# Wider gate matmuls and full selector rows in a fused GRU, quantized MLP and expert kernel

### What is the reference?

```python
def cell(h, x):                      # 256 steps, one after another
    i_r, i_z, i_n = split(x @ W_ih + b_ih)
    h_r, h_z, h_n = split(h @ W_hh + b_hh)
    r, z = sigmoid(i_r + h_r), sigmoid(i_z + h_z)
    n = tanh(i_n + r * h_n)
    return (1 - z) * n + z * h

x = x + bitlinear(gated(bitlinear(gru(x))))          # "attn" in the kernel
y = conv4(x, cond)
scores = softmax(y @ gate_w.T)
topk_w, topk_ids = top_k(scores, 6)                  # weights normed to sum 1
out = sum_e combine[:, e, None] * (silu(y @ w1_e.T) * (y @ w3_e.T)) @ w2_e.T
out = x + out + shared_expert(y)
```

### Which lines change?

The matmuls of the r and z gates stream 16 columns instead of 4: the state is repeated four times, and the sums go to four places of the bank, 128 columns apart, of which the first is read. The n gate is as before. The selector and its operand go from 48 rows to 128, the added ones zero. The product with the token's weight is no longer one VectorE instruction that reads the bank: ScalarE copies the half bank to SBUF (`cs`), and GpSimd multiplies. In the plan the product then takes none of VectorE's room in a slot, and the next selector matmul waits for the copy rather than the product.

```diff
@@ -31,6 +31,7 @@
 BLOCK = 2 * P
 BLOCKS = TILES // 2
 RING = 16
+WIDTH = 512 // (RING * NC * NB)
 KK = 4
 HALO = NB * (KK - 1)
 
...
@@ -90,7 +91,7 @@
 
 
     never = 10 ** 6
-    pe, at = {}, {name: {} for name in ("u", "o", "c", "sig", "t", "t2", "a", "split", "result")}
+    pe, at = {}, {name: {} for name in ("u", "o", "c", "cs", "sig", "t", "t2", "a", "split", "result")}
     done = lambda name, c, t: c < 0 or at[name].get(c, never) < t
     gu = [Piece("gu", c, part) for c in range(CHUNKS) for part in range(12)]
     outs = [Piece("o", c, part) for c in range(CHUNKS) for part in range(3)]
...
@@ -104,7 +105,7 @@
         credit += (FAT if is_fat(t) else PACE if t < T else TAIL_PACE) - attn_columns(t)
         if pairs and done("u", pairs[0], t - 1) and t > BLOCK_AT[pairs[0] // NF] + R_CT:
             c = pairs[0]
-            if c % NF == NSH or done("a", c - 1, t):
+            if c % NF == NSH or done("cs", c - 1, t):
                 todo.append(Piece("c", pairs.pop(0), 0))
                 at["c"][c] = at["c"][c + 1] = t
                 credit -= 512
...
@@ -143,10 +144,15 @@
         c = queue["sig"][0] if queue["sig"] else None
         if c is not None and done("u", c, t) and done("split", c - 3, t):
             at["sig"][queue["sig"].pop(0)] = t
+        c = queue["a"][0] if queue["a"] else None
+        if c is not None and done("c", c, t + 1) and (c % NF == NSH or done("a", c - 1, t)):
+            at["cs"].setdefault(c, t)
+        if c is not None and done("t2", c, t) and done("cs", c, t + 1):
+            at["a"][queue["a"].pop(0)] = t
         room = (4 if is_fat(t) else 2 if t < T else 3) - min(1, attn_vector(t))
         while room > 0:
-            ready = [(c, name) for name, after in (("a", "t2"), ("t2", "t"), ("t", "sig")) for c in queue[name][:1]
-                     if done(after, c, t + 1) and (name != "a" or done("c", c, t + 1))]
+            ready = [(c, name) for name, after in (("t2", "t"), ("t", "sig")) for c in queue[name][:1]
+                     if done(after, c, t + 1)]
             if not ready:
                 break
             c, name = ready[0]
...
@@ -192,7 +198,7 @@
         whh_hi, whh_lo = sb("whh_hi", [P, NC, 768], F16), sb("whh_lo", [P, NC, 768], F16)
         tg, td = sb("tg", [P, NC, 2 * FF], BF16), sb("td", [P, FC, D], BF16)
         identf, identb = sb("identf", [P, P], F32), sb("identb", [P, P], BF16)
-        selb = sb("selb", [48, ROWS], BF16)
+        selb = sb("selb", [P, ROWS], BF16)
         ng_b, nd_b = sb("ng_b", [P, D], F32), sb("nd_b", [P, FF], F32)
         cond = sb("cond", [P, NC, NB], F32)
         gw = sb("gw", [P, NC, E], F32)
...
@@ -224,11 +230,12 @@
         tap = sb("tap", [P, NC, P], F32)
 
         xc_hi = sb("xc_hi", [P, 2, NC, BLOCK], F32R)
-        cT = sb("cT", [48, BLOCK], BF16)
-        c3 = sb("c3", [P, 2, 3 * E], BF16)
+        cT = sb("cT", [P, BLOCK], BF16)
+        c3 = sb("c3", [P, 2, P], BF16)
         rt = sb("rt", [P, 8, 2, E + 2], F32)
         rs = sb("rs", [P, 8, 2], F32)
         m8 = sb("m8", [P, 2, 8], F32)
+        cs = sb("cs", [P, BLOCK], F32)
 
 
         base = nc.sbuf_base if not callable(nc.sbuf_base) else nc.sbuf_base()
...
@@ -295,7 +302,7 @@
             down_pe x1_dve x1T_pe x1T_act conv_tap conv_sum conv_last halo_act xhi_act xlo_pool
             xt_in0 xt_in1 sm_link r_link
             r_log r_max r_d r_sig r_e r_inv r_sum r_isum r_p r_m8 r_m8set r_rep r_chosen r_csum r_guard r_icsum r_c r_c3 r_cT r_cT_act
-            m_g m_u m_c m_sig m_t m_t2 m_a m_hi m_lo m_o y_done y_out""".split()
+            m_g m_u m_c m_cs m_sig m_t m_t2 m_a m_hi m_lo m_o y_done y_out""".split()
         S = {n: sem(n) for n in names}
         block = ctx.enter_context(nc.Block())
 
...
@@ -444,34 +451,37 @@
                 project(0, m6)
             e.wait_ge(S["whh_split"], 1)
 
-            def gate(out_of, g, wts, part):
-
+            def wide(sums, slot, c):
+
+                o = NC * NB * slot + NB * c
+                return sums[:, :].rearrange("p (w r) -> p w r", w=WIDTH)[:, :, o:o + NB]
+
+            def gate(sums, slot, g, wts, part):
                 for c in range(NC):
                     for k in range(NC):
                         for wt in wts:
-                            mm = e.matmul(out_of(c), wt[:, k, g * D + c * P:g * D + (c + 1) * P],
-                                          h16[:, part, 12 * k + 2:12 * k + 12:3],
+                            mm = e.matmul(wide(sums, slot, c), wt[:, k, g * D + c * P:g * D + (c + 1) * P],
+                                          h16[:, part, 12 * k + 2:12 * k + 12:3].rearrange("p (w b) -> p w b", w=1).broadcast_to([P, WIDTH, NB]),
                                           start=False, stop=False, skip_group_check=True)
                 return mm
 
+            def candidate(out_of, wt, parts):
+                for c in range(NC):
+                    for k in range(NC):
+                        mm = e.matmul(out_of(c), wt[:, k, 2 * D + c * P:2 * D + (c + 1) * P],
+                                      h16[:, parts, 12 * k + 2:12 * k + 12:3], start=False, stop=False, skip_group_check=True)
+                return mm
+
             def gru(n):
                 slot = n % RING
-                r_of, z_of = lambda c: R[:, slot, c, :], lambda c: Z[:, slot, c, :]
                 e.wait_ge(S["h_hi"], n + 1)
-                gate(r_of, 0, (whh_hi, whh_lo), 0)
-                gate(lambda c: N[:, slot, c, :, 0], 2, (whh_lo,), 0)
+                gate(bR, slot, 0, (whh_hi, whh_lo), 0)
+                candidate(lambda c: N[:, slot, c, :, 0], whh_lo, 0)
                 e.wait_ge(S["h_lo"], n + 1)
-                gate(r_of, 0, (whh_hi,), 1).then_inc(S["r_ready"], 1)
-                for c in range(NC):
-                    for k in range(NC):
-
-                        mm = e.matmul(N[:, slot, c, :, 0:2].rearrange("p b e -> p e b"),
-                                      whh_hi[:, k, 2 * D + c * P:2 * D + (c + 1) * P],
-                                      h16[:, :, 12 * k + 2:12 * k + 12:3],
-                                      start=False, stop=False, skip_group_check=True)
-                mm.then_inc(S["n_ready"], 1)
-                gate(z_of, 1, (whh_hi, whh_lo), 0)
-                gate(z_of, 1, (whh_hi,), 1).then_inc(S["z_ready"], 1)
+                gate(bR, slot, 0, (whh_hi,), 1).then_inc(S["r_ready"], 1)
+                candidate(lambda c: N[:, slot, c, :, 0:2].rearrange("p b e -> p e b"), whh_hi, slice(0, 2)).then_inc(S["n_ready"], 1)
+                gate(bZ, slot, 1, (whh_hi, whh_lo), 0)
+                gate(bZ, slot, 1, (whh_hi,), 1).then_inc(S["z_ready"], 1)
 
             def burst():
 
...
@@ -541,7 +551,7 @@
                     if B < BLOCKS - 1:
                         e.wait_ge(S["hw_dve"], 2 * B + 3)
                     for t in range(2):
-                        mm = e.transpose(bA16[0:48, t * P:(t + 1) * P], c3[:, t, :], identb[:, :])
+                        mm = e.transpose(bA16[:, t * P:(t + 1) * P], c3[:, t, :], identb[:, :])
                     mm.then_inc(S["r_cT"], 1)
 
             def experts(piece):
...
@@ -566,7 +576,7 @@
                     if j == NSH:
                         e.wait_ge(S["r_cT_act"], B + 1)
                     if routed(c) > 0:
-                        e.wait_ge(S["m_a"], routed(c))
+                        e.wait_ge(S["m_cs"], routed(c))
                     for d in range(2):
                         mm = e.matmul(bC[:, 256 * d:256 * d + 256], selb[:, (j + d - NSH) * P:(j + d - NSH + 1) * P], cT[:, :],
                                       start=True, stop=True)
...
@@ -705,9 +715,15 @@
                     e.wait_ge(S["r_cT"], B + 1)
                     if B > 0:
                         e.wait_ge(S["m_c"], NR // 2 * B)
-                    e.activation(cT[:, :], bA16[0:48, 0:BLOCK], ACT.Copy).then_inc(S["r_cT_act"], 1)
+                    e.activation(cT[:, :], bA16[:, 0:BLOCK], ACT.Copy).then_inc(S["r_cT_act"], 1)
 
             def experts(t):
+                for c in chunks_at(t, "cs"):
+                    d = (c % NF - NSH) % 2
+                    if routed(c) > 0:
+                        e.wait_ge(S["m_a"], routed(c))
+                    e.wait_ge(S["m_c"], routed(c) // 2 + 1)
+                    e.activation(cs[:, :], bC[:, 256 * d:256 * d + 256], ACT.Copy).then_inc(S["m_cs"], 1)
                 for c in chunks_at(t, "split"):
                     if c > 1:
                         e.wait_ge(S["m_o"], c - 1)
...
@@ -1001,11 +1017,6 @@
                 for c in chunks_at(t, "t2"):
                     e.wait_ge(S["m_t"], c + 1)
                     e.tensor_tensor(act[:, c % 3, :], bM[c % 2][:, 256:512], act[:, c % 3, :], ALU.mult).then_inc(S["m_t2"], 1)
-                for c in chunks_at(t, "a"):
-                    d = (c % NF - NSH) % 2
-                    e.wait_ge(S["m_c"], routed(c) // 2 + 1)
-                    e.wait_ge(S["m_t2"], c + 1)
```

(9 more changed lines are left out.)

### Where does the old version spend its time?

The page is one execution under the profiler, slowest core; times in us unless marked ns, Lnnn a source line. Parts: engine busy times, 40 slices in busy tenths (PEclk is TensorE's granted clock), DMA queues, the critical chain, the costliest instruction groups (busy, mean ns, idle before and its releaser), DMA issues.

```text
span 735.0 us, 25485 instructions
## 1 busy us (share of the span) xinstructions
PE 685.8 (93%) x10540; PEld 619.3 (84%) x10540; DVE 405.7 (55%) x1705; ACT 260.7 (35%) x1177; POOL 258.6 (35%) x458
## 2 busy tenths in 40 slices
PE   7999966567999999999999999999999999989997
PEld 5888855455799999989999989989999989879996
DVE  4676565664477644544555544554455544466554
ACT  4455464454244323323233222323222332333332
POOL 0243277666132442342221342134221224344332
PEclk9555555555899855555555555555555555999999
DMA  9143233221000100000000000000000000000000
GB/s 304 57 145 115 77 102 108 73 75 52 2 3 3 32 2 2 2 30 3 16 2 3 31 2 2 2 2 30 2 3 24 2 2 3 1 1 16 1 2 14
DMA packets 12644, 24.80 MB, mean 34 GB/s; under 512 B 1984, under 2 KB 5184, under 8 KB 12400
## 3 DMA queue, kind: packets, MB, share of 16 engines
q1 hardware_dynamic: 12096, 22.38, 9.5%
q10 hardware_dynamic: 432, 0.79, 0.3%
HBM read 19.37 MB, written 3.80 MB: 32 GB/s over the span
## 4 chain that ended last, share of the span: by engine, by line
PE 85%; DVE 6%; ACT 3%; POOL 3%; issue 2%; DMA 1%; POOLq 0%; SPq 0%; DVEq 0%; ACTq 0%
PE bM L561 29%; PE bO L588 14%; PE bR L452 11%; PE bZ L452 10%; PE bN L468 4%; PE bN L452 3%; PE bC L571 2%; PE bM L438 2%; DVE h L843 2%; PE bA L509 2%; PE bA L522 1%; PE bO L438 1%; ACT steps L656 1%; DMA wf<-in_w_ih 1%; ACT h_mul L653 1%
## 5 line engine op out<-in xcount | busy, mean ns | idle before, releaser
L452 PE MATMUL bR<-h,whh_hi 128*128 128x4 f16 x2048 | 155.7, 171 | 35.8 <-DVE h L843 31.9
L452 PEld LDWEIGHTS bR<-h,whh_hi 128*128 128x128 f16 x2048 | 121.8, 106 | 63.3 <-DVE h L843 43.9
L823 DVE TENSOR_TENSOR_SCAN n_sum<-n_mul,bN 128x24 f32<-128x24 f32 x256 | 51.6, 201 | 161.4 <-ACT n_mul L651 159.5
L651 ACT ACTIVATE n_mul<-bR 128x8 f32<-128x8 f32 x256 | 46.2, 180 | 264.7 <-PE bR L452 263.3
L1138 POOL TENSOR_TENSOR act_lo<-act,act_hi 128x256 fp32r<-128x256 f32 x100 | 74.3, 744 | 173.1 <-ACT act_hi L718 173.1
L561 PE MATMUL bM<-xc_hi,w_hi 128*128 128x256 f32 x400 | 130.5, 369 | 3.9 <-DVE act L1003 3.8
L561 PE MATMUL bM<-xc_lo,w_hi 128*128 128x256 f32 x400 | 128.7, 362 | 0.1
L561 PE MATMUL bM<-xc_hi,w_lo 128*128 128x256 f32 x400 | 127.9, 363 | 0.0
L452 PE MATMUL bZ<-h,whh_hi 128*128 128x4 f16 x2048 | 117.2, 166 | 0.0
L561 PEld LDWEIGHTS bM<-xc_hi,w_hi 128*128 128x128 f32 x400 | 93.3, 255 | 9.7 <-DVE act L1003 5.5
L452 PEld LDWEIGHTS bZ<-h,whh_hi 128*128 128x128 f16 x2048 | 101.0, 102 | 0.0
(11 more groups left out here) (200 smaller groups left out, 1328.6 us busy)
## 6 DMA issues: line engine op xcount, KB each, us to landing
stage<-in_w SPq DMA_DIRECT2D x37, 256.0 KB, 2.7
gi_scratch<-gis SPq DMA_DIRECT2D x7, 384.0 KB, 3.6
gi<-gi_scratch SPq DMA_DIRECT2D x7, 384.0 KB, 3.1
wgf<-in_wgT SPq DMA_DIRECT2D x1, 1408.0 KB, 10.4
xt<-in_xtok SPq DMA_DIRECT2D x8, 128.0 KB, 3.1
out<-x SPq DMA_DIRECT2D x8, 128.0 KB, 1.8
whf<-in_w_hh ACTq DMA_DIRECT2D x1, 768.0 KB, 4.6
wf<-in_w_ih SPq DMA_DIRECT2D x2, 384.0 KB, 6.8
```

What stands on the lines that cost most here:

```text
L452: mm = e.matmul(out_of(c), wt[:, k, g * D + c * P:g * D + (c + 1) * P], h16[:, part, 12 * k + 2:12 * k + 12:3], start=False, stop=False, s ...
L651: e.activation(n_mul[:, :, 2], flat(R[:, slot, :, :]), ACT.Sigmoid, scale=1 / WS).then_inc(S["r_done"], 1)
L823: e.tensor_tensor_scan(flat(n_sum[:, :, :]), flat(n_mul[:, :, :]), N[:, slot].rearrange("p c b e -> p (c b e)"), 0.0, ALU.mult, ALU.add).t ...
```

### What were the times without the change?

| What | Value |
|---|---|
| Time of the profiled execution, its span | 736.82 us, 735.0 us |
| TensorE busy | 685.8 us (93%) |
| TensorE weight loads busy | 619.3 us (84%) |
| VectorE busy | 405.7 us (55%) |
| ScalarE busy | 260.7 us (35%) |
| GpSimd busy | 258.6 us (35%) |
| Mean granted TensorE clock | 0.625 of full speed |
| Chain that ended last, TensorE's share | 85% |

### What happened to the run time?

Run time went down by 8.9%.

The kernel after takes 670.3 us (667.27 to 673.93) against 736.9 us of the kernel before: a ratio of 0.9115, 95% interval 0.9077 to 0.9152. The profiled execution took 672.36 us, its span is 670.5 us. Medians are of all executions of a kernel, ratios of the undisturbed (fast) ones alone; this matters where a kernel's executions lie 15 us and more apart.

A forecast was written before the change was run, and what follows sets the result against it. From about 190 us TensorE was taken to have no gap, so its clock sets the scan's time: 732 - 117 = 615 us if the clock holds, 635 us with a sixth of those steps at half clock; range 610 to 740 us.

The forecast's parts named there:

- From 190 us on TensorE has no gap, so a step costs what the clock makes of its matmuls: In the scan, other work fills the waits; a step takes 1.90 us at full clock, 2.77 us at half clock.
- Wider gates are free: In the gate matmuls, 16 columns need 13 ns at 1.2 GHz, within the 27 ns between starts at half clock.
- The clock is held: In the scan from 250 to 625 us, the fuller stream keeps full clock: 136 steps take 258 instead of 375 us.
- A sixth of the steps at half clock, because transposes and router matmuls stream little: Among the scan's 136 steps, a sixth stay at half clock, so the gain is about 97 us instead of 117.
- Nothing of the product's move lies on the path that sets the end: Product by the token's weight: GpSimd's 0.74 us and ScalarE's copy of some 0.4 us add nothing, as neither is near full.

### Why was the prediction right in direction and range, and wrong in its sum?

**The main cause.** The 16-column gate matmuls keep TensorE at its higher clock (2.4 GHz) for most of the scan. With nothing but the wide gates added, the kernel took 628.9 us instead of 736.9, and the mean granted clock of the scan behind 190 us went from 0.57 to 0.98. With the gates narrowed again and the two other parts kept, it took 717.5 us (701.88 to 726.43). The full change took 670.3 us, because moving the product to ScalarE and GpSimd gave some 45 us back: with that move alone undone it took 624.9 us.

**"From 190 us on TensorE has no gap, so a step costs what the clock makes of its matmuls": right.** The kernel before had 432.5 us busy in 432.5 us of scan. 136 steps at 1.90 us (full clock) instead of 2.77 us (half clock) were to give 117 us; wide gates alone gave 108 us, with three short falls left and 6.5 us in which TensorE was idle (329.0 - 322.5). The sum was right for that part.

**"Wider gates are free": right.** At half clock the matmuls of the z gate start 26 ns apart with 16 columns and 27 ns with 4. The Trainium skill, "TensorE: Matmul & The Clock Gate", section "Wait — 56ns, not 53.3ns?", says that start-to-start never drops below about 25 ns however small the matmul is; the traces here agree, with 26 ns.

**"The clock is held": half right.** It is not held, it returns. In every kernel here it fell within 120 us of the burst of wide matmuls that ends at about 190 us. Before, it was down from 252 to 622 us with TensorE 100% busy; with wide gates alone the stretches at 0.5 were short enough for a mean of 0.98. The Trainium skill, "TensorE: Matmul & The Clock Gate", section "What's actually happening", says that the default state is throttled and activity releases the throttle. In this trace 370 us at 1.2 GHz with no idle time did not release it, so a profile without gaps does not tell that the clock is up.

**"A sixth of the steps at half clock, because transposes and router matmuls stream little": the right size by luck, for the wrong reason.** A mean clock of 0.91 over 357.5 us is 64 us at half clock, which is 23 steps of 2.77 us, a sixth of 136; they cost 23 x 0.87 = 20 us, what the prediction had set aside. But with wide gates alone transposes and router were there as well, and the mean was 0.98. The falls that the full change adds follow pauses of TensorE: each of the ten falls in its scan came within 4 us of the start of a pause of over 0.4 us, though not every such pause brought one, and after the pause of 2.4 us at 518.4 us it ran 16 us at 0.5. Most of the half clock was thus part of the cost of the product's move. With the product back on VectorE no pause of the scan was over 0.74 us and the mean clock of the scan was 0.98 too. A pause is not needed for a fall: in the kernel before the clock fell at 252 us without one.

**"Nothing of the product's move lies on the path that sets the end": wrong, and it cost 45 us.** This is the step that failed. I looked at shares of busy time (ScalarE 35%, GpSimd 35%) and not at orders. GpSimd's product stands behind its chain of small operations of the MLP (about 2.2 us from 515.0 us), ScalarE's copy waits for the product before, and the scan's sigmoids stand behind that copy. With the product back on VectorE, without the copy and with the old plan, wide gates and full rows kept, the kernel took 624.9 us. With the copy and the new plan kept and only the multiply on VectorE, it took 638.1 us. So 32 us are GpSimd's, 13 us the copy's and the plan's, which no run parts. In the scan the loss is 357.5 - 326.2 = 31 us: TensorE's idle time grew by 15 us (23.8 against 8.6), and the rest goes with a mean clock of 0.91 instead of 0.98. The tail lost 16 us more (123.0 against 106.6 us), of which 11 came back with the multiply on VectorE (111.7 us); which waits these are I did not read. The 45 us hold for wide gates: with narrow ones the move and the full rows together gained 19 us. The multiply takes 737 ns on GpSimd; on VectorE it took 451 ns with the same operands, and 418 ns when it read the bank. The Trainium skill, "GPSIMD Engine Reference", section "Engine selection", names about twice VectorE's time for two-input elementwise work; here it is 1.6 times (737 against 451 ns).

**The selector's full rows** changed the time by 0.6% (624.9 against 628.9 us, wide gates in both), which these runs cannot tell from nothing.

**Net.** 635 us forecast, 670.3 measured. The gain of 117 us and the 20 us taken off for half clock both came out about right, the second by luck. What the sum had at nothing are TensorE's pauses in the scan (23.8 us) and the longer tail (123.0 against 112.5 us, 10.5 us). The other 5 us are the start: I subtracted from 732 us, and the kernel before took 736.9 when it was measured again. Together that is 39 us, against 35 that are missing.

**What stays open.** Why widening 24 short matmuls brings the clock back, and 256 columns in one extra matmul do not. With that matmul after the expert work the kernel took 760.5 us, with full weights there 754.5 us, and between the n and z gates 760.2 us (749 to 768 us in all twelve executions), against 634 to 655 us for gates of 8 columns, which add only 96 columns a step. One difference is that wider gates lengthen no step and the extra matmul lengthens each. No run here tells that apart from the width itself. Narrow gates with the product on GpSimd also returned to full clock now and then, which I can't explain either. Whether 16 columns do better than 8 is not clear: two of four executions with 8 came within 1% of the 628.9 us with 16.

### What carries over to other kernels?

If TensorE has no gap but its granted clock is 0.5, look for matmuls so short that their spacing does not depend on their columns, and try widening them: here it cost nothing and gave 108 us of 737. Try that part alone before bundling it. Before moving work to an engine with a low share, read what stands before and behind it in that engine's order, and whether a recurrence waits there: a pause of 2 us in the scan cost up to 16 us of half clock behind it.

### What did the runs show of the hardware that I had not expected?

- TensorE can be 100% busy for 370 us (252 to 622 us in the kernel before) at a granted clock of 0.50.
- A fall was followed by a return within 16 us (521 to 537 us, full change, gates of 16 columns), after up to 34 us (gates of 8), or not in 350 us (gates of 4 with one extra matmul of 256 columns a step).
- Widening 24 matmuls from 4 to 8 columns (96 more columns a step) brought the clock back during the scan; an extra matmul of 256 columns a step never did in three profiles, with an identity or full weights, outside the gates or among them.
- Matmuls of 4 and of 16 columns start 26 to 27 ns apart at half clock.
- Pauses of TensorE of 2.4 to 2.8 us were followed by 7 to 16 us at half clock in the kernel after, while in the kernel before the clock fell without any pause.
